# A mixture-of-experts layer behind attention: VectorE's round with its waits behind operations of other chains

**Profiler page.** How to read it: one execution, slowest core, us unless ns; L and a number is a source line. 1 busy time by engine, 2 the same in 40 slices (tenths; PEclk the granted TensorE clock), 3 DMA queues, 4 the chain that set the end, 5 groups by cost and what they waited for, 6 DMA issues and landing times.

```text
span 720.1 us, 16149 instructions
## 1 busy us (share of the span) xinstructions
PE 645.8 (90%) x3692; PEld 421.9 (59%) x3693; DVE 455.2 (63%) x1863; ACT 354.0 (49%) x1004; POOL 260.2 (36%) x459
## 2 busy tenths in 40 slices
PE   3975863999999999999999999999999999999594
PEld 1442431667676766767676666767666666666241
DVE  4798889686877788687867778585552111111066
ACT  3765455464646556464646556454333333333134
POOL 6224323143443434343344434253445111111145
PEclk9999998899999999999999999999999999999898
DMA  7999020344454544454453544454456644434494
GB/s 217 315 279 268 11 74 15 107 148 135 126 158 133 161 140 127 140 159 144 124 156 119 180 124 139 125 168 139 146 179 195 207 158 141 135 130 158 137 388 176
DMA packets 73761, 113.11 MB, mean 157 GB/s; under 512 B 39117, under 2 KB 52943, under 8 KB 73696
## 3 DMA queue, kind: packets, MB, share of 16 engines
q1 hardware_dynamic: 63600, 82.23, 37.2%
q0 software_dynamic: 10096, 30.17, 13.0%
HBM read 93.80 MB, written 20.46 MB: 159 GB/s over the span
## 4 chain that ended last, share of the span: by engine, by line
PE 68%; DVE 16%; issue 6%; ACT 6%; POOL 2%; DMA 1%; DVEq 0%; SPq 0%; ACTq 0%; POOLq 0%
PE bank L807 29%; PE bank L830 22%; PE bank L817 5%; PE bank L1023 3%; DVE gu_w L1304 2%; PE bank L861 2%; ACT L679 1%; PE bank L942 1%; DVE ln_stats L1051 1%; ACT work L726 1%; DMA gu_w<-expert_out 1%; DVE work L1062 1%; DVE sm_total L1088 1%; PE bank L958 1%; ACT gated_hidden L679 1%
## 5 line engine op out<-in xcount | busy, mean ns | idle before, releaser
L807 PE MATMUL bank<-gu_w,xT_buf 128*128 x1278 | 283.6, 358 | 9.8 <-DVE gu_w L1304 9.7
L830 PE MATMUL bank<-down_w,hT 128*128 128x256 f32 (+2 forms) x852 | 224.5, 386 | 2.7 <-ACT hT L687 1.2
L679 ACT ACTIVATE gated_hidden<-bank 128x230 f32<-128x230 f32 (+1 forms) x213 | 77.4, 363 | 252.5 <-PE bank L807 249.7
L807 PEld LDWEIGHTS bank<-gu_w,xT_buf 128*128 128x128 bf16 x1278 | 124.0, 97 | 124.0 <-issue 11.1
L1229 DVE TENSOR_TENSOR gated_hidden<-gated_hidden,bank 128x230 f32<-128x230 f32 (+1 forms) x213 | 83.2, 390 | 164.8 <-ACT gated_hidden L679 156.8
L830 PEld LDWEIGHTS bank<-down_w,hT 128*128 128x128 f32 (+2 forms) x852 | 145.9, 191 | 17.5 <-issue 3.7
L553 POOL TENSOR_TENSOR pace<-half 128x1 bf16<-128x1 bf16 x103 | 20.6, 200 | 277.4 <-ACT y_buf L693 190.9
L817 PE MATMUL bank<-identf,gated_hidden 128*128 128x128 f32 (+2 forms) x426 | 81.7, 274 | 4.4 <-DVE gated_hidden L1229 2.9
L817 PEld LDWEIGHTS bank<-identf,gated_hidden 128*128 128x128 f32 (+2 forms) x426 | 56.6, 135 | 39.0 <-DVE gated_hidden L1229 6.1
L584 POOL DMA_INDIRECT expert_out<-y_buf,meta x71 | 72.6, 1022 | 15.0 <-issue 9.4
L563 POOL DMA_INDIRECT dispatched<-payload,slot x64 | 64.2, 1003 | 22.3 <-issue 22.3
(11 more groups left out here) (162 smaller groups left out, 804.5 us busy)
## 6 DMA issues: line engine op xcount, KB each, us to landing
down_w<-in_down_dram SPq DMA_DIRECT2D x71, 768.0 KB
gu_w<-in_gate_up_dram POOLq DMA_DIRECT2D x8, 1376.0 KB, 14.4
gu_w<-expert_out SPq DMA_DIRECT2D x14, 512.0 KB, 10.2
gu_w<-in_gate_up_dram POOLq DMA_DIRECT2D x8, 688.0 KB, 17.4
work<-in_base_dram SPq DMA_DIRECT2D x32, 128.0 KB, 4.6
out_dram<-gu_w SPq DMA_DIRECT2D x7, 512.0 KB, 2.6
xT_buf<-dispatched SPq DMA_TRANSPOSE x142
residual<-work SPq DMA_DIRECT2D x16, 128.0 KB, 4.5
```

Source lines behind the costliest of these rows:

```text
L679: act.activation(gated[:, k, 0:w], ps_gu[k][:, 0:w], ACT.Silu).then_inc(s_gated, 1)
L807: last = pe.matmul(ps_gu[k][:, 0:w], xT_buf[:, n, q // PARTS, :], gu_w[:, bass.ds(first + q, 1), THIRD_AT[k]:THIRD_AT[k] + w] .rearrange(" ...
L830: last = pe.matmul(ps_out, hT[0:size, k, q, :], down_w[0:size, n % 2, at:at + DIM], start=(k == 0 and q == 0), stop=(k == 2 and q == 1))
```

**Starting point.**

- median of 3 runs: 723.87 us (722.25 to 725.35)
- profiled execution, its span: 721.92 us, 720.1 us
- busy over the span: PE 90%, DVE 63%, ACT 49%, POOL 36%
- 72 to 126 us: PE, DVE busy of 54 us: 32.5, 48.2 us
- 162 to 480 us: PE, DVE busy of 318 us: 312.9, 243.8 us
- chain that ended last: PE 68%, DVE 16%, issue 6%, ACT 6%, POOL 2%
- L1053 `ln_sum`, mean of one: 161 ns
- L1075, L1076, L1077 (two folds, reduction of the last), mean of one: 425, 292, 420 ns
- L1088, a reduction over 128 x 1024 bf16, mean of one: 1207 ns
- L1062, L1067, two operations each, started back to back: 0.48, 0.48 us

**Computes.**

```python
def attention(base):                       # base 16 x 256 x 256, bf16, two heads of 128
    q, k, v = relu(base @ Wq.T + bq), relu(base @ Wk.T + bk), relu(base @ Wv.T + bv)
    scores = einsum('bhqd,bhkd->bhqk', q, k) * scale
    y = einsum('bhqk,bhkd->bhqd', softmax(scores), v)
    return relu(y @ Wo.T + bo)

def experts(x):                            # 8 experts, 688 hidden units, each token goes to 2
    logits = xf @ router_w.T
    top_v, top_i = top_k(logits, 2)
    probs = softmax(top_v.astype(float32))
    g = einsum('th,efh->etf', xf, gate_w)
    u = einsum('th,efh->etf', xf, up_w)
    y = einsum('etf,ehf->eth', silu(g) * u, down_w)
    return einsum('te,eth->th', combine, y)    # combine: probs at the two chosen experts

x = x + layernorm(attention(layernorm(x)))
x = x + layernorm(experts(layernorm(x)))
```

**Change tried.** VectorE's round is written out as one list. `chain` now also gives `mark`, which counts an operation on its semaphore and returns the wait as a function, to be called later; between an operation and the wait for its result the list places operations of another chain, and weight units (`low_part`) in part. `ln_sum`, which nothing reads, is gone, and so is the link between the reciprocal and the centring of a norm. The softmax's maximum is one reduction over the 1024 scores in place of two folds and a reduction. Some operations change their part: the centring, scaling and addition of the second norm (`which` 1) stand in part 3 instead of 4, its centring ahead of the softmax differences; `select` stands in part 4 instead of 3; the centring and scaling of the third norm stand in part 6, before the softmax's quotients, instead of 7; the projection of keys and the values' bias and relu in parts 10 and 11 stand between the steps of the routing. Other engines' lists are as they were.

```diff
+            def mark(ins):
+
                 n[0] += 1
                 ins.then_inc(semaphore, 1)
-                eng.wait_ge(semaphore, start + n[0])
-            return link, n
+                value = start + n[0]
+                return lambda: eng.wait_ge(semaphore, value)
+
+            def link(ins):
+                mark(ins)()
+            return mark, link, n
...
-            def norm_stats(link, which, src):
+            def norm_stats(mark, which, src):
                 for t in range(ROW_TILES):
                     ins = dve.bn_stats(ln_stats[:, which, t, :], src[:, t, :])
-                link(ins)
-                dve.tensor_tensor(ln_sum[:, which, :], ln_stats[:, which, :, 1], ln_stats[:, which, :, 4], ALU.add)
+                return mark(ins)
+
+            def norm_mean(which):
                 for t in range(ROW_TILES):
                     ins = dve.bn_aggr(ln_mv[:, which, t, :], ln_stats[:, which, t, :])
                 ins.then_inc(s_var[which], 1)
-            def norm_rows(link, which, b, src, dsts, centred):
+            def centre(mark, which, b, src, centred):
                 dve.wait_ge(s_root[which], b + 1)
-                link(dve.reciprocal(ln_inv[:, which, :], ln_std[:, which, :]))
+                dve.reciprocal(ln_inv[:, which, :], ln_std[:, which, :])
                 for t in range(ROW_TILES):
                     ins = dve.tensor_scalar(centred[:, t, :], src[:, t, :], ln_mv[:, which, t, 0:1],
                                             None, ALU.subtract)
-                link(ins)
-                for d in dsts:
-                    for t in range(ROW_TILES):
-                        ins = dve.tensor_scalar(d(t), centred[:, t, :], ln_inv[:, which, t:t + 1], None, ALU.mult)
+                return mark(ins)
+
+            def scale(which, centred, dst):
+                for t in range(ROW_TILES):
+                    ins = dve.tensor_scalar(dst(t), centred[:, t, :], ln_inv[:, which, t:t + 1], None, ALU.mult)
...
-            def softmax_maxima(i, link):
-                dve.wait_ge(s_s, 2 * i)
-                link(dve.tensor_scalar(probs[:, :], probs[:, :], SCALE_BF16, None, ALU.mult))
-                p4 = probs[:, :].rearrange("p (u n) -> p u n", u=4)
-                fold = sm_fold[:, :, :]
-                link(dve.tensor_tensor(fold, p4[:, :, 0:P], p4[:, :, P:2 * P], ALU.max))
-                link(dve.tensor_tensor(fold[:, :, 0:P // 2], fold[:, :, 0:P // 2], fold[:, :, P // 2:P], ALU.max))
-                link(dve.tensor_reduce(sm_max[:, :], fold[:, :, 0:P // 2], AX.X, ALU.max))
-
-            def softmax_differences():
-                p4 = probs[:, :].rearrange("p (u n) -> p u n", u=4)
-                for u in range(4):
-                    ins = dve.tensor_scalar(p4[:, u, :], p4[:, u, :], sm_max[:, u:u + 1], None, ALU.subtract)
-                ins.then_inc(s_sub, 1)
...
-                    if p == 2 and has(i, 1):
-                        softmax_maxima(i, link5)
-                    if p == 3 and has(i, 1):
-                        softmax_differences()
-                    if p == 3 and selects:
-                        link6, n6 = chain(dve, c_sel, (m + 1) * SEL_LINKS)
-                        select(link6, picks, False)
-                    if p == 4 and has(i, 2):
-                        residual_sum(i, par, pair, link2)
-                    if p == 5 and has(i, 2):
-                        norm_stats(link2, 2, rows(x1[:, par, :]))
-                    if p == 5 and selects:
-                        selected(link6, picks, [chosen_tiles[:, par, t, GROUP - picks:] for t in range(2)])
-                        assert n6[0] == SEL_LINKS, n6
-                    if p == 5 and has(i, 0):
...
+                attends, leaves, sends = has(i, 1), has(i, 2), has(i, 3)
+
+                def tile_part(p):
                     tile = tile_at(i, m, p)
                     if tile is not None:
                         multiply(*tile, p % 3)
...
+                if has(i, 0):
+                    wait(dve, s_xT_ps, i)
+                    centred = centre(mark0, 0, i, x3, xn3)
+                low_part(i, 0)
+                if sends:
+                    dve.wait_ge(s_place_ps, i - 2)
+                    dve.tensor_copy(total[:, :], ps_total)
+                    placed = mark4(dve.tensor_tensor(
+                        place[:, :, :], ps_place.rearrange("p (t e) -> p t e", t=ROW_TILES),
+                        region_start[:, :].unsqueeze(1).to_broadcast([P, ROW_TILES, EXPERTS]), ALU.add))
+                if has(i, 0):
+                    centred()
+                    scale(0, xn3, lambda t: xn3[:, t, :]).then_inc(s_xn, 1)
+                if sends:
+                    placed()
+                    dve.tensor_tensor(picked2[:, :, :, :], chosen[:, :, :, :],
+                                      place[:, :, :].unsqueeze(2).to_broadcast(each), ALU.mult).then_inc(s_placed, 1)
+                tile_part(0)
+
+                if sends:
+                    dve.wait_ge(s_gexp, i - 2)
+                    more = mark4(dve.tensor_scalar(denom[:, :], gap_exp[:, :], 1.0, None, ALU.add))
+                    dve.wait_ge(s_placed, i - 2)
+                    summed = mark4(dve.tensor_reduce(slotf[:, :, :], picked2[:, :, :, :], AX.X, ALU.add))
+                    more()
+                    first = mark4(dve.reciprocal(prob[:, :, 0], denom[:, :]))
+                    told = mark4(dve.tensor_copy(pay_out[:, :, :, DIM // 2], dest[:, :, :]))
+                    summed()
+                    dve.tensor_copy(slot[:, other, :], slotf[:, :, :].rearrange("p t k -> p (t k)"))
+                if leaves:
+                    dve.wait_ge(s_o, i - 1)
+                    biased = mark2(dve.tensor_tensor(
+                        o, o, row_bias[:, 1:2, :].to_broadcast([P, ROW_TILES, DIM]), ALU.add))
+                if sends:
+                    first()
+                    dve.tensor_tensor(prob[:, :, 1], prob[:, :, 0], gap_exp[:, :], ALU.mult)
+                    told()
+                    dve.tensor_scalar(dest[:, :, :], dest[:, :, :], SEQ, None, ALU.add).then_inc(s_slot, 1)
+                    assert n4[0] == SEND_LINKS, n4
+                if leaves:
+                    biased()
+                    relued = mark2(dve.tensor_scalar(o, o, 0.0, None, ALU.max))
+                low_part(i, 1)
+                tile_part(1)
+                if leaves:
+                    relued()
+                    known = norm_stats(mark2, 1, o)
+
+                if attends:
+                    dve.wait_ge(s_s, 2 * i)
+                    scaled = mark5(dve.tensor_scalar(probs[:, :], probs[:, :], SCALE_BF16, None, ALU.mult))
+                low_part(i, 2)
+                if leaves:
+                    known()
+                if attends:
+                    scaled()
+                    highest = mark5(dve.tensor_reduce(sm_max[:, :], p4, AX.X, ALU.max))
+                if leaves:
+                    norm_mean(1)
+                tile_part(2)
+
+                if leaves:
+                    centred = centre(mark2, 1, i - 2, o, o)
+                if attends:
+                    highest()
+                    for u in range(4):
+                        ins = dve.tensor_scalar(p4[:, u, :], p4[:, u, :], sm_max[:, u:u + 1], None, ALU.subtract)
+                    ins.then_inc(s_sub, 1)
+                if leaves:
+                    centred()
+                    normed = mark2(scale(1, o, lambda t: o[:, t, :]))
+                low_part(i, 3)
+                if leaves:
+                    normed()
+                    dve.wait_ge(s_xa[par], 16 * pair)
+                    wait(dve, s_x1_saved[par], 16 * (pair - 1))
+                    dve.tensor_tensor(z, rows(x_again[:, par, :]), o, ALU.add).then_inc(s_x1, 1)
+                tile_part(3)
+
+                if leaves:
+                    dve.wait_ge(s_x1, i - 1)
+                    known = norm_stats(mark2, 2, z)
+                low_part(i, 4)
+                if leaves:
+                    known()
+                if selects:
+                    _, link6, n6 = chain(dve, c_sel, (m + 1) * SEL_LINKS)
+                    select(link6, picks, False)
+                tile_part(4)
+                if leaves:
+                    norm_mean(2)
+
+                if selects:
+                    selected(link6, picks, [chosen_tiles[:, par, t, GROUP - picks:] for t in range(2)])
+                    assert n6[0] == SEL_LINKS, n6
+                if has(i, 0):
+                    projection(i, par, 0)
+                low_part(i, 5)
+                tile_part(5)
+
+                if attends:
+                    dve.wait_ge(s_exp, i)
+                    summed = mark5(dve.tensor_reduce(sm_total[:, :], p4, AX.X, ALU.add))
+                if leaves:
+                    wait(dve, s_sent[par], SENT * (pair - 1))
+                    centred = centre(mark2, 2, i - 2, z, o)
+                if attends:
+                    summed()
```

(208 more changed lines are left out.)

9 lines of the change are left out of this document (removed).

**Outcome.** Change in run time: +3.0%.

The changed kernel takes 745.52 us (744.78 to 746.45, 4 runs), the kernel before 723.85 us beside it: a ratio of 1.030 (95% interval 1.028 to 1.032), 21.7 us slower. The profiled execution took 745.12 us, with a span of 743.3 us.

What follows compares the result with a forecast made beforehand. The prediction took TensorE to bound the kernel from round 6 on and VectorE from 54 to 126 us. Its terms, 724 + 26 for eleven rounds - 1 for the early rounds, sum to 749 us; it predicted 748 us, range 724 to 758.

Steps and rivals of the forecast that it cites:

- The wait and what stands behind it: Part 3, rounds that dispatch: VectorE idles about 2.8 us for GpSimd's root, and the softmax quotients end 2.7 us later.
- VectorE's idle time: After the multiply ending at 312.2, until GpSimd's root is ready at 314.9: about 2.8 us in every round that dispatches.
- The third norm's 0.9 us: The last norm now comes before the softmax quotients: 0.9 us of their delay, summed as 2.5 + 0.9 - 0.7 = 2.7 us.
- What TensorE loses per round: Rounds 6 to 16, TensorE waiting for late quotients: 2.4 us per round, +26 us over eleven rounds.
- the room that TensorE had: Before the quotients: TensorE already waited 0.41 us at 323.36; other rounds have a few tenths of slack.
- The first stage: Early rounds: round 2 gains about 2 us; rounds 3 to 5 gain 2 us each, lose nearly 3; together -1 to +1.
- the hidden waits: VectorE's list: some twenty waits hidden, each worth 0.04 to 0.1 us, part of about 2 us of VectorE per round.
- the stall for the root: Early rounds 3 to 5: the same VectorE stall for GpSimd's root loses nearly 3 us in each.
- the gain of 2 us a round: Early rounds, VectorE: `ln_sum` removed, maximum steps traded for one reduction and waits hidden save about 2 us per round.
- The sum: Whole kernel: 724 + 26 - 1 = 749 us; predicted 748 us, with 0.80 for slower.
- VectorE was 75% busy: From round 6 on: VectorE, 75% busy, must only deliver in time, while TensorE is 98% busy.

**Why the prediction was right, and where its parts were off.**

**The main cause: VectorE meets the root of the second norm 2.9 us too early, once in every round, and everything behind that wait is late.** The change moved the centring of the second norm to the start of part 3, right behind the multiply of part 2. The root that it needs stands in GpSimd's list behind four indirect DMAs of about 1.3 us each, start to start. VectorE waited for it 29.1 us in ten rounds with tiles, where the kernel before did not wait at all. Two runs show it from two sides: with parts 3 to 5 filled as before, and all else of the change kept, the kernel took 722.5 us; with VectorE's list untouched and only the root computed ahead of the sends, it took 722.9 us, against 745.5 us for the changed kernel and 723.5 us for the one before. The same move made alone in the kernel before, its waits as they were, cost 31 us (754.6 us). That is more than in the changed kernel; 5.4 us of the excess lie in three rounds with a stop of VectorE at the edge of the loop, which the changed kernel does not show.

**The wait and what stands behind it: right in mechanism and size.** The prediction put VectorE's idle time at 2.8 us (2.93 measured), from two times: the end of the multiply of part 2 and the end of the root. It had the softmax's quotients, for which TensorE comes in each round, end 2.7 us later; counted from TensorE's placing step they end after 20.15 us instead of 17.75 in an ordinary round, 2.4 us later. The third norm's 0.9 us ahead of the quotients was part of that sum, and with this norm put back behind them the kernel gained 8 us (737.3 us).

**What TensorE loses per round: too large.** The prediction took 2.4 us a round, 26 us in eleven rounds. From the first tile to TensorE's use of the quotients in round 16 the stretch grew by 15.9 us; the last ten of these rounds have 14.7 us of it, 1.5 us each. The mis-sized term is the room that TensorE had: the prediction read it from a round in which TensorE already waited 0.41 us for the quotients, and gave the others "a few tenths". That was one of three rounds slowed by VectorE's own stop of 2.7 to 3.0 us at the edge of the loop. An ordinary round had 0.7 us of room (the quotients ended 17.75 us after the placing step, TensorE came for them at 18.46 us), so that 2.4 us of delay cost 1.7 us there; and the changed kernel no longer shows that stop, so the three slow rounds got back part of what they lost.

**The first stage: missed.** The prediction had the hidden waits and the stall for the root about cancel there, -1 to +1 us; the first tile starts 6.6 us later (133.4 us against 126.9). The step that failed is the gain of 2 us a round that it counted there. VectorE's saving was real: it was busy 85.4 instead of 95.6 us from 18 us to the first tile, about 2.3 us a round. But the waits for the root came to 11.6 us instead of 1.2, and the waits for TensorE's and ScalarE's share of the weight units rose from 5.3 to 15.4 us, a term that the prediction did not have. The stall for the root was sized about right (nearly 3 us in each of three rounds, 10.4 us more measured); the units took back the gain that was to pay for it. The change uses units as fillers between an operation and its wait, ahead of the rest of the part; a unit whose remainder is not ready then holds up the chain that it was to fill. With the stall removed and the units still early the first tile came no more than 1.2 us sooner than before: at 126.9 us with parts 3 to 5 put back, at 125.6 us with the root computed ahead of the sends. With parts 3 to 5 put back and the units at the ends of their parts it came at 122.1 us and the kernel took 716.4 us, 1.1% faster than before. That this is due to their place is shown. TensorE's granted clock does not explain it: from 18 to 127 us it was 0.83 with the units early and 0.85 with them late, and the kernel before, at 0.90, had its first tile no earlier than 126.9 us. VectorE's waits for the units fell by 5.4 us between these two runs (16.8 to 11.4 us), about as much as the first tile gained; why they fell no further is not shown.

**The sum.** 748 us were predicted (the terms, 724 + 26 - 1, add up to 749) and 745.5 measured. That they lie so close is in part luck, for two errors of opposite sign lie in the sum: about 10 us too much in the rounds with tiles and about 7 us too little ahead of them. That VectorE was 75% busy in the rounds with tiles is a slip without effect (243.8 of 318 us are 77%).

**Where the expected gain of the hidden waits went.** With tiles running, VectorE's time is not what ends a round, so a shorter list is worth nothing there: with the stall removed an ordinary round still took 32.2 us, against 32.1 in the kernel before. In the first stage, where it counts, the waits for the early units took it back. The single maximum changed nothing to speak of: one reduction of 1.22 us in place of two folds and a reduction of 1.14 us together.

That one wait delays operations that do not need its result is what a list in strict order does. The Trainium skill (PSUM — Partial Sum Buffer, "Engine vs sequencer instructions") says that the queues of ScalarE, VectorE and GpSimd are strictly first in, first out, and the trace agrees: the softmax differences, whose maximum was ready, started at 327.5 us, right behind the centring that had waited for GpSimd until 327.0.

**What to carry to other kernels.**

Before an operation is moved forward on an engine that works in order, look up in the trace when its last input from another engine is ready, and what stands ahead of that input in the other engine's list: here four DMA issues, 5 us, and computing the root ahead of them in GpSimd's list removed the whole loss of 22 us. The same holds for fillers: an operation hides a wait only if its own input is there. Read the room for delay in a typical round, not in the one whose wait caught the eye.

**What the runs showed of the hardware.**

On VectorE a wait for the preceding operation's result costs more than the gap that the profile shows as idle, since operations that do not wait overlap. In the changed kernel's selection, an operation that waits for no one starts 0.08 us after the one before, and one that waits for it 0.18 to 0.21 us after. Timeline of VectorE, changed kernel; L1109 follows L1107 without a wait, and L1116 follows L1115 without one; L1115 waits for L1114, and starts 0.21 us after it, though the gap between them is only 0.03 us:

```profile
299.01 0.15 DVE L1107 TENSOR_TENSOR reached<-nth,upto 1x32 f32<-1x32 f32 x1
299.09 0.15 DVE L1109 TENSOR_TENSOR row_step<-start_row 1x8 f32<-1x8 f32 x1
...
299.77 0.18 DVE L1114 TENSOR_REDUCE sel_row<-stepped 1x4 f32<-1x32 f32 x1
299.98 0.15 DVE L1115 TENSOR_TENSOR tiles_run<-tiles_run,taken 1x8 f32<-1x8 f32 x1
300.06 0.20 DVE L1116 SCALAR_TENSOR_TENSOR sel_rowf<-sel_row,start_row,nth_row 1x4 f32<-1x4 f32 x1
```

The Trainium skill (VectorE: DVE Perf Modes, "The DRAIN you can't avoid") says of eight copies in a row that a semaphore after each costs nothing over one after the last; the same section says that "a next op that is not held starts earlier". The rows above agree with the second statement. The first does not carry over to these short operations: 0.08 us without the wait, 0.18 to 0.21 us with it. No run here repeats the copies. Some twenty waits hidden and five operations fewer a round (three `ln_sum`, and one reduction in place of two folds and a reduction) took VectorE from 95.6 to 85.4 us of busy time in four and a half rounds; about 2 us of that are `ln_sum`, and no run separates the rest.

The stop at the edge of the loop was not foreseen either. In the kernel before VectorE waited for nothing that the profile shows at the start of three rounds, 8.6 us in all and up to 3.0 us at a time; with only the norm and the selection moved in that kernel it was 8.3 us, and in the changed kernel 0.5 us at the same place. Where TensorE had room such a round lasted 0.8 us longer than an ordinary one (32.9 against 32.1 us), and where each round waited for VectorE about 1.8 us longer (35.7 against 33.9 us). What ends this wait is not shown; no run was made for it.
